# Attention on eight cores: the second chunk's blocks held in reverse order, one product per level for both chunks' inverses

## The diff under test

The tokens 128 to 255 of every sequence reach the kernel with their eight blocks of 16 in reverse order. A reordered view of keys, queries and the read-out weights turns them back where the order of time matters. At each level the lower-left factor of one chunk and the mirrored one of the other fill complementary halves of one 128x128 matrix `W`, which GpSimd makes with one addition for each sequence. One product gives both chunks' `Z`, a second gives both off-diagonal parts. The last level is done in the same way, as a third full level. Products over 256 columns that take the second chunk in its turned view are split into products over 128 columns. The transposed blocks go to DRAM in four transfers of a quarter of the blocks each. The table `AT` is replaced as a whole.

```diff
+        def turned(ap):
+            return ap.rearrange("p (b r) -> p b r", r=BLK)[:, ::-1, :]
+        def straight(ap):
+            return ap.rearrange("p (b r) -> p b r", r=BLK)
+        def alternate(pair, w, late):
+            return bass.AP(pair.tensor, pair.offset + (P if late else 0),
+                           [pair.ap[0], [2 * w, P // 2 // w], [w - P if late else P + w, 2], [1, w]])
+        def inverses(u, p):
+            return N[u % R2][:, 2 * p:2 * p + 2, :].rearrange("p j c -> p (j c)")
...
-        LEVELS = 2
+        LEVELS = 3
...
-                for dram, src in ((N_dram, Xb), (M_dram, XbT)):
-                    sp.dma_start(diagonal(dram), src[:, :, :]).then_inc(s_Xo, 16)
+                sp.dma_start(diagonal(N_dram), Xb[:, :, :]).then_inc(s_Xo, 16)
+                sp.wait_ge(s_X, 2 * u + 2)
+                for p in range(CH):
+                    for t in range(NT):
+                        at = (NT * p + t) * NB + t
+                        sp.dma_start(early_diagonal(M_dram, p, t), XbT[at:at + NB - 1:2, :, :]).then_inc(s_XTo, 16)
...
+            def joined_decays(u):
+                for b, p in batches(u):
+                    s = slot(b, R2)
+                    pool.wait_ge(s_U, NT * (b + 1))
+                    if u:
+                        pool.wait_ge(s_Zp[LEVELS - 1], b - CH + 1)
+                    pool.tensor_tensor(straight(W[p][:, :]), turned(U[s][:, P:T]), turned(U[s][:, T:T + P]), ALU.add
+                                       ).then_inc(s_W, 1)
...
-                        act.copy(Z[p][:, :, :], h[p][:, 0:2 * P]).then_inc(s_Z[n], 1)
+                        act.copy(Z[p][:, :], h[p][:, 2 * P:3 * P]).then_inc(s_Z[n], 1)
...
-            def Z_last_out(u):
-            def N_last_out(u):
...
                         dve.copy_predicated(
-                            columns(N[u % R2][:, 2 * p:2 * p + 2, :].rearrange("p j c -> p (j c)"), w, 1),
-                            pairs[:, n, :].bitcast(I32).rearrange("p (b c) -> p b c", c=w),
-                            columns(h[p][:, 2 * P:4 * P], w, 1)).then_inc(s_N[n], 1)
+                            alternate(inverses(u, p), w, True),
+                            pairs[:, n, :].bitcast(I32).rearrange("p (i j c) -> p i j c", j=2, c=w),
+                            h[p][:, 3 * P:4 * P].rearrange("p (i j c) -> p i j c", j=2, c=w)).then_inc(s_N[n], 1)
...
             def gram(u):
-                    pe.matmul(f0[p][:, 0:T], kT[p][:, 0:P], kT[p][:, :], start=True, stop=True)
-                    pe.matmul(f0[p][:, T:T + P], kT[p][:, P:T], kT[p][:, P:T], start=True, stop=True).then_inc(s_G, 1)
+                    pe.matmul(f0[p][:, 0:P], kT[p][:, 0:P], kT[p][:, 0:P], start=True, stop=True)
+                    pe.matmul(f0[p][:, P:T], kT[p][:, 0:P], turned(kT[p][:, P:T]), start=True, stop=True)
+                    pe.matmul(f0[p][:, T:T + P], kT[p][:, P:T], turned(kT[p][:, P:T]), start=True,
+                              stop=True).then_inc(s_G, 1)
...
             def values_queries(u):
-                    pe.matmul(f1[p][:, T:2 * T], vT[s][:, 0:P], qT[s][:, :], start=True, stop=True).then_inc(s_B0p, 1)
+                    pe.matmul(f1[p][:, T:T + P], vT[s][:, 0:P], qT[s][:, 0:P], start=True, stop=True)
+                    pe.matmul(f1[p][:, T + P:2 * T], vT[s][:, 0:P], turned(qT[s][:, P:T]), start=True,
+                              stop=True).then_inc(s_B0p, 1)
...
             def half_product(n):
-                        for j, c in ((0, slice(0, P)), (1, slice(T, T + P))):
-                            last = pe.matmul(h[p][:, j * P:(j + 1) * P], U[s][:, c], M[u % R2][:, 2 * p + j, :],
-                                             start=True, stop=True)
+                        pe.matmul(h[p][:, 2 * P:3 * P], W[p][:, :], M[u % R2][:, p, :], start=True,
+                                  stop=True).then_inc(s_Zp[n], 1)
...
             def off_diagonal(n):
-                        for j in range(NT):
-                            last = pe.matmul(h[p][:, (2 + j) * P:(3 + j) * P], Z[p][:, j, :], N[u % R2][:, 2 * p + j, :],
-                                             start=True, stop=True)
+                        pe.matmul(h[p][:, 3 * P:4 * P], Z[p][:, :], alternate(inverses(u, p), w, True), start=True,
+                                  stop=True).then_inc(s_Np[n], 1)
...
-            def half_product_last(u):
-            def off_diagonal_last(u):
...
             def read_out(u):
-                    pe.matmul(h[p][:, 0:T], kn[s][:, 0, :], Pm[p][:, 0:T], start=True, stop=False)
-                    pe.matmul(h[p][:, P:T], kn[s][:, 1, :], Pm[p][:, T:T + P], start=False,
+                    pe.matmul(h[p][:, 0:P], kn[s][:, 0, :], Pm[p][:, 0:P], start=True, stop=True)
+                    pe.matmul(h[p][:, P:T], kn[s][:, 0, :], turned(Pm[p][:, P:T]), start=True, stop=False)
+                    pe.matmul(h[p][:, P:T], kn[s][:, 1, :], turned(Pm[p][:, T:T + P]), start=False,
                               stop=True).then_inc(s_op, 1)
```

More of the change, by code:

```diff
@@ L56, in phase_attention @@
     PITCH = NB * (BLK * P + BLK)
+    TURNED = NB * (BLK * T - BLK)
     ident, peak = K.ident, K.peak
@@ L63, in phase_attention @@
     R3 = 3
-    AT = {"load_x": 0, "load_xT": 90, "stats0": 1248, "rstd0": 1531, "rrow": 2480, "xnT": 2882, "xbo": 4100,
[3 rows of a table removed]
-           "invert": 5759, "inverse_out": 6878, "inverse_in": 6970, "Zp": [7911, 8402, 8698],
[3 rows of a table removed]
-           "load_ctx": 7321, "cxm": 8536, "cxc": 8574, "ctr": 9134, "cT": 9178, "tr": 9508,
[3 rows of a table removed]
-           "load_w": 5, "kept": 4103, "quantise": 4192,
-           "jp": [5403, 5623, 5843, 6063, 6283, 6503, 6723, 6943, 7163, 7383, 7603, 7823, 8043, 8263, 8483, 8703, 8923, 9143],
-           "je": [5513, 5733, 5953, 6173, 6393, 6613, 6833, 7053, 7273, 7493, 7713, 7933, 8153, 8373, 8593, 8813, 9033, 9253]}
+    AT = {"load_x": 1251, "load_xT": 3250, "stats0": 30, "rstd0": 1435, "rrow": 1751, "xnT": 1883,
+          "xbo": 7132, "kabp": 2543, "kab": 2471, "ab": 1948, "ss": 1874, "arow": 2838, "rk": 3951,
+          "kn": 2509, "qgp": 2641, "qg": 2221, "vp": 3668, "vT": 2498, "ktr": 3441, "kT": 2241, "G": 3750,
+          "D": 2697, "U": 3113, "B0p": 3836, "B0": 3010, "U_out": 6006, "blocks_in": 6157, "W": 6011,
+          "invert": 4854, "inverse_out": 7112, "inverse_in": 7143, "Zp": [5912, 7069, 7134],
+          "Z": [5312, 5708, 6513], "Np": [6713, 7085, 7544], "N": [6191, 6934, 7039], "NT": [6975, 7100],
+          "M": [5655, 6374], "A0p": 7677, "A0": 6534, "B1p": 7717, "B1": 6564, "A1p": 7729, "P": 7326,
+          "op": 7751, "oT": 7593, "wop": 7776, "x1": 7611, "load_ctx": 7674, "cxm": 5651, "cxc": 7254,
[3 rows of a table added]
+          "kept": 3524, "quantise": 2477,
+          "jp": [4611, 4904, 5006, 5065, 5122, 5169, 5384, 6133, 6768, 6779, 7066, 7082, 7871, 7914, 8053, 10617, 10620, 16714],
+          "je": [4027, 4163, 4610, 5117, 5254, 5290, 5295, 5653, 5681, 7253, 7627, 9421, 10115, 10406, 10697, 11179, 11704, 20169]}
     PERIOD = 2938
@@ L148, in phase_attention @@
         N = ring(R2, "N", [P, 2 * CH, P])
-        M = ring(R2, "M", [P, 2 * CH, P])
-        Z = ring(CH, "Z", [P, NT, P])
+        M = ring(R2, "M", [P, CH, P])
+        W = ring(CH, "W", [P, P])
+        Z = ring(CH, "Z", [P, P])
         A0 = ring(CH, "A0", [P, P])
@@ L192, in diagonal, with turned_diagonal, turned_rows, early_diagonal @@
                     .rearrange("b (r c) -> b r c", c=P)[:, :, 0:BLK])
+        def turned_diagonal(dram):
+            return bass.AP(dram.tensor, dram.offset + (NB - 1) * BLK, [[TURNED // NB, 2 * CH * NB], [T, BLK], [1, BLK]])
+        def turned_rows(dram, p):
+            return bass.AP(dram.tensor, dram.offset + NT * p * TURNED, [[T, P], [TURNED, NT], [1, P]])
+        def early_diagonal(dram, p, t):
+            return bass.AP(dram.tensor, dram.offset + p * PITCH + t * (PITCH // NB),
+                           [[2 * (PITCH // NB), NB // 2], [P, BLK], [1, BLK]])
         s_w = sem("weights")
@@ L207, in phase_attention @@
         s_Xo = sem("inverse_out")
+        s_XTo = sem("turned_inverse_out")
         s_Ni = sems(R2, "inverse_in")
+        s_Mi = sems(R2, "turned_inverse_in")
         s_x2o = sems(CH * RX, "x2_stored")
@@ L238, in phase_attention @@
         s_X = sem("inverse_blocks")
[L239 to L244, removed]
+        s_W = sem("W")
+        s_Zp = [sem(f"Z_product{n}") for n in range(LEVELS)]
+        s_Z = [sem(f"Z{n}") for n in range(LEVELS)]
+        s_Np = [sem(f"N_product{n}") for n in range(LEVELS)]
+        s_N = [sem(f"N{n}") for n in range(LEVELS)]
+        s_NT = [sem(f"N_turned{n}") for n in range(LEVELS - 1)]
+        s_M = [sem(f"M{n}") for n in range(LEVELS - 1)]
         s_A0p = sem("A0_product")
@@ L360, in blocks_in @@
                 if u:
-                    sp.wait_ge(s_Xo, 32 * u)
+                    sp.wait_ge(s_Xo, 16 * u)
                 for dst in (Gb, Xb):
```

(106 more changed lines are left out.)

30 lines of the change are left out of this document (14 added, 16 removed), and 12 rows, old and new, of the table AT.

## What the kernel has to compute

```python
def step(S, inp):
    q_t, k_t, v_t, a_t, b_t, g_t = inp
    Sk = jnp.einsum('bij,bj->bi', S, k_t)
    a = a_t[:, :, None]
    b = b_t[:, :, None]
    S_new = a * (S - b * (Sk[:, :, None] * k_t[:, None, :])) + b * (v_t[:, :, None] * k_t[:, None, :])
    o = jnp.einsum('bi,bij->bj', q_t, S_new) * g_t
    return (S_new, o)
```

## Where the time went without the edit

| | before |
|---|---|
| time, median of 3 runs | 1777.65 us |
| span of the profiled execution (slowest core) | 1763.3 us |
| instructions of that core | 31677 |
| spans of the eight cores | 1750.9 to 1763.3 us |
| PE busy | 1550.0 us (88%) |
| PEld busy | 1197.6 us (68%) |
| DVE busy | 1234.0 us (70%) |
| ACT busy | 956.3 us (54%) |
| POOL busy | 802.1 us (45%) |

### Profiler output for the unedited kernel

The page is one execution under the profiler, slowest core; times in us unless marked ns, Lnnn a source line. Parts: engine busy times, 40 slices in busy tenths (PEclk is TensorE's granted clock), DMA queues, the critical chain, the costliest instruction groups (busy, mean ns, idle before and its releaser), DMA issues. The chain is left out here.

```text
span 1763.3 us, 31677 instructions; the slowest of 8 cores (1750.9 to 1763.3 us)
## 1 busy us (share of the span) xinstructions
PE 1550.0 (88%) x10042; PEld 1197.6 (68%) x10042; DVE 1234.0 (70%) x3532; ACT 956.3 (54%) x2471; POOL 802.1 (45%) x1672
## 2 busy tenths in 40 slices
PE   6799999999999999999999959999558888876776
PEld 5588888888888888888888734444236666653565
DVE  4367777777777666767675458999747767753997
ACT  3355555555555565655555548898514554443442
POOL 3556465656565655556564336676431211110121
PEclk9899999999999999999999969999769999997898
DMA  5344343433232323232331136222200201001000
GB/s 146 76 122 132 101 121 96 108 84 99 83 99 80 103 79 105 76 106 76 94 89 49 42 117 194 84 78 67 67 28 7 55 7 55 13 7 39 21 28 30
DMA packets 222101, 135.01 MB, mean 77 GB/s; under 512 B 76104, under 2 KB 220656, under 8 KB 221936
## 3 DMA queue, kind: packets, MB, share of 16 engines
q1 hardware_dynamic: 220272, 132.14, 26.9%
q10 hardware_dynamic: 1664, 0.86, 0.2%
HBM read 92.58 MB, written 40.37 MB: 75 GB/s over the span
## 5 line engine op out<-in xcount | busy, mean ns | idle before, releaser
L1007 PE MATMUL a_f<-a_xT,a_Wqgv 128*128 128x256 f32 x768 | 179.3, 383 | 0.1
L449 POOL TENSOR_TENSOR a_rstd<-a_mv,a_lneps 128x4 f32<-128x4 f32 x96 | 19.2, 200 | 312.2 <-DVE a_mv L750 311.4
L1007 PEld LDWEIGHTS a_f<-a_xT,a_Wqgv 128*128 128x128 f32 x768 | 141.3, 191 | 23.1 <-issue 6.3
L742 DVE BATCH_NORM_STATS2 a_stats<-a_x 128x6 f32<-128x256 f32 x384 | 134.1, 411 | 9.0 <-DMA a_x<-in_x 9.0
L488 POOL TENSOR_TENSOR a_Xb<-a_Xb,a_outer 32x14 f32<-32x14 f32 (+6 forms) x448 | 114.2, 255 | 35.1
L484 POOL TENSOR_TENSOR a_outer<-a_Xb,a_Gb 32x14 f32<-32x14 f32 (+6 forms) x448 | 112.3, 251 | 35.3
L1450 PE MATMUL b_g<-b_xT,k_wg 128*128 128x512 bf16 (+1 forms) x384 | 115.8, 383 | 13.4 <-DVE b_h L1410 12.6
L1410 DVE SCALAR_TENSOR_TENSOR b_h<-b_u,b_su,b_si 128x512 f32<-128x512 f32 (+1 forms) x128 | 92.8, 740 | 33.7 <-ACT b_si L1363 29.5
L1397 DVE TENSOR_REDUCE b_parts<-b_h 128x1 f32<-128x1024 f32 x96 | 115.6, 1206 | 0.0
L1450 PE MATMUL b_u<-b_xT,k_wu 128*128 128x512 bf16 (+1 forms) x384 | 115.1, 381 | 0.0
L1325 POOL TENSOR_TENSOR b_h<-b_upp,b_sip 128x512 f32<-128x512 f32 x64 | 81.3, 1270 | 68.8 <-PE b_t L1429 38.7
(11 more groups left out here) (354 smaller groups left out, 4339.4 us busy)
## 6 DMA issues: line engine op xcount, KB each, us to landing
a_x<-in_x SPq DMA_DIRECT2D x64, 256.0 KB, 4.0
a_xT<-in_xT SPq DMA_DIRECT2D x64, 256.0 KB, 4.7
xn_scratch<-a_xno SPq DMA_DIRECT2D x64, 256.0 KB, 2.3
b_x<-xn_scratch SPq DMA_DIRECT2D x32, 512.0 KB, 3.8
a_U_rows<-a_U SPq DMA_DIRECT2D x64, 128.0 KB, 1.8
a_N<-a_N_rows SPq DMA_DIRECT2D x32, 256.0 KB, 2.9
a_M<-a_M_rows SPq DMA_DIRECT2D x32, 256.0 KB, 3.4
h_scratch<-b_h SPq DMA_DIRECT2D x8, 768.0 KB, 6.7
```

Source lines behind the costliest of these rows:

```text
L742: dve.bn_stats(stats[n][p][:, t, :], x[s][:, t, :]).then_inc(s_st[n], 1)
L1007: last = pe.matmul(bank[:, at:at + T], Wqgv[:, m, k, :], xT[s][:, k, :], start=k == 0, stop=k == ND - 1)
```

## Expected

TensorE was taken to bound the attention stage. Per sequence, 1.42 us saved less 0.35 us for splits gave 1.07 us, over 64 sequences 68 us; 6 us was taken off for waits, giving 1716 us, range 1695 to 1745.

## On the chip

New time over old: 1.011, so slower.

The changed kernel takes 1798.5 us (median; the fastest run 1792.7), the kernel before 1779.1 us beside it on the same chip. The ratio of the two is 1.011, with a 95% interval of 1.0076 to 1.0144: 1.1% slower.

A forecast was written before the change was run, and what follows sets the result against it.

The forecast's parts named there:

- TensorE sets the pace of the attention stage: Steady attention stage: TensorE is busy 197.44 of 200 us, so work leaving its list leaves the time if other engines keep up.
- The price of idle: Attention stage: 6 us taken off the saving for engines coming closer and TensorE idling more under the new order of issue.
- The products removed: Attention levels, each sequence: products of 2.17 and 0.87 us go, six 128x128 products of 1.62 us come; 1.42 us less.
- Busy over count: Pricing of TensorE's six new 128x128 products in each sequence: about 0.27 us each, 1.62 us together.
- The splits: Three TensorE products over 256 columns become two over 128 each: 0.05 to 0.17 us per split, about 0.35 us a sequence.
- Reversed views are free on TensorE: TensorE's products reading reversed views of 16 columns: taken to cost nothing extra, with no profile row showing it.
- the later stages and the drain stay as they are: The attention stage's end, TensorE busy 30.04 of 50 us at clock 0.73, and all later stages: no change.
- VectorE and GpSimd have room: Attention stage: VectorE gains one masked copy and GpSimd one addition for each sequence; both have over 20% free.
- The way to the other side: New order or slower reversed views starve TensorE, 3 us idle for each of 32 units: about 1806 us; chance of slower 0.08.

## Afterwards

### Why the prediction missed

The prediction said 1716 us and faster; it is 1798.5 us and 1.1% slower (ratio to the kernel before 1.011). The attention stage is 32 units of two sequences. "The new order" is the table of issue that came with the change, "the old order" the one of the kernel before. Point by point:

- *TensorE sets the pace of the attention stage, so what leaves its list leaves the time.* This is the step that failed. TensorE was busy 98.7% of the stage before. Each engine issues in a fixed order, so a chain of work that leaves TensorE, goes through other engines and comes back to it has a length of its own. In the old order these chains came back in time: the load of `M`, the transposed block inverses, was issued 8.4 us before its product. The new order let two of them come back later than TensorE's list: the round trip of the block inverses (`U` to DRAM, inversion on GpSimd, `M` back: 23.6 us, plus 6.3 us until the next trip starts, 29.9 us), and, hidden behind it, the keys' decays. With the first level's product moved to stand right before the next unit's keys' product, the wait for `M` was gone, but TensorE waited 1.7 us a unit for the decays, and the ratio was 1.0199.
- **The main cause of the slowdown is the new order of issue.** Put on the old products alone, it made the kernel before 2.2% slower (ratio 1.0219, 1.0175 to 1.0263). The new products took 1.011 in the new order and 0.989 (0.9818 to 0.9963), 1.1% faster than the kernel before, in the old order with one step moved, so that the last level's masked copy stood early enough on VectorE. The old order just as it was did not suit them either: 1.0132 (1.0092 to 1.0171), with a wait of 1.6 us a unit for that copy. With two steps of the new order moved, the first level's product and GpSimd's bias addition, the changed kernel went from 1.011 to 1.0043.
- *The price of idle.* The prediction took off 6 us for waits of the new order. In a unit at full clock TensorE waits 1.33 us for `M`, which takes back the whole net saving of 1.18 us (29.86 us a unit against 30.0). The rest fits the clock. Over 200 to 1000 us the granted clock was 0.95, 0.98, 0.98 and 0.96 in the four stretches, mean 0.97, where it had been 1.00. That is some 52 us at the lower level, 1.2 GHz, half of which, up to 26 us over 26 units, is lost. It fits the 30.9 us that the mean unit took on this, the slowest core. Another core waited for `M` just as long (25.7 against 25.0 us from 300 to 900 us) at a mean clock of 0.99 instead of 0.97, and took 30.4 us a unit; its span was 1767.4 us against 1791.0. In one unit traced closely the clock fell to 0.50 right behind a wait of 1.74 us; that the one brings the other was not tested by itself, and equal waits did not bring an equal clock.
- *The products removed: 1.42 us for each sequence.* Mis-sized by a factor of two. Between the starts of TensorE's steps, both kinds of products in the old order of issue (the new ones with the masked copy moved), the six product steps of a unit (two sequences) took 0.90, 0.89, 1.07, 1.11, 0.79 and 0.80 us before, 5.56 in all, and 0.44, 0.44, 0.74, 0.89, 0.84 and 0.88 with the new products, 4.23: 1.33 us a unit, where 2.84 were predicted. Levels two and three depend on each other through a copy on ScalarE or VectorE. The last level's two products and what follows them:

```profile
517.43 0.87 PE L1086 MATMUL a_h<-a_M,a_U 64*64 64x64 f32 x8
518.22 0.87 PE L1094 MATMUL a_h<-a_N,a_Z 64*64 64x64 f32 x8
519.02 1.13 PE L1102 MATMUL a_h<-a_B,a_N 128*128 128x256 f32 x4
```

```profile
594.64 0.71 PE L1095 MATMUL a_h<-a_M,a_W 128*128 128x128 f32 x4
595.48 0.71 PE L1107 MATMUL a_h<-a_N,a_Z 128*128 128x128 f32 x4
596.36 1.13 PE L1124 MATMUL a_h<-a_B,a_N 128*128 128x256 f32 x4 [0.16 <-DVE a_N L863]
```

  The first fence is the kernel before, the second the new products in the old order with the copy moved. In the latter, TensorE's weight load for the second product of levels two and three waits each time for the copy of the first (300 to 900 us):

```profile
PEld a_h L1107 <- ACT a_Z L686: 13.2, 41, 0.3
```

  Half of the records in a step save half of its time only while another step can fill in behind it (the first level: 0.90 to 0.44). In the chain of the last levels a step takes 0.74 to 0.89 us from start to start with four records of 128x128 or eight of 64x64, since product, copy and next product follow one another. "Busy over count" gave 0.27 us for a product (two records) because eight records stood in a row.
- *The splits add 0.35 us for each sequence.* Too much: 0.10, 0.03 and 0.02 us a unit for the keys' product, the values' product and the read-out, 0.08 us for each sequence. The net saving of TensorE's list is 1.33 - 0.15 = 1.18 us a unit, 38 us over 32 units, where 68 were predicted. 30.0 - 1.2 = 28.8 us a unit would be reached only without any new wait; the best run (new products, old order, copy moved) had 29.4 us, 0.68 of it a wait for the gate alpha from ScalarE.
- *Reversed views are free on TensorE, and the later stages and the drain stay as they are.* Right: 276 ns for a product with the view and 280 without, and 778 against 780 us behind the last load of `M`.
- *VectorE and GpSimd have room.* Right in sum, wrong in place. Both are under 80% busy, but the new order ran GpSimd's 2.5 us addition beside VectorE's four scalings of the keys, which then took 784 ns in the mean instead of 279: 2 us more on the chain to the decays. Moved away, they took 281 ns again.
- The way to the other side that was named, an order of issue that starves TensorE in every unit, with 1806 us, is what happened. Its chance was put far too low, as TensorE's 98.7% was read as room on all other engines.

Open: which order would let TensorE's saving through whole. The third chain (exponentials and squares on ScalarE behind GpSimd's `nms`, then alpha) was seen to take over in two runs (0.68 and 1.4 us a unit), but no run shortened it.

### What to carry to other kernels

A bottleneck at 98.7% says nothing of how far behind the next chain is. Before a fixed order of issue is replaced, follow each chain that leaves the busy engine and returns, and compare its length plus the work between its return and its next start with the period. Price a step of a dependent chain by the distance from start to start, not by busy time over count. And when a wait is removed and the time stays, look for the wait that it hid: here the decays hid behind `M`, and alpha behind the decays in one order and behind the copy into `N` in the other.

### What the runs showed of the hardware

- Four `TENSOR_SCALAR` of 128x128 f32 on VectorE, SBUF to SBUF, took 2.90 us beside two GpSimd additions of 128x512 (2.49 us), 0.87 us without them: the first two 1.29 and 1.30 us, the other two as without. GpSimd's additions kept their 1.26 us. The profile counts the blocked time as VectorE's busy time: over 300 to 900 us this group has 58.0 us after and 17.5 before.
- After two slices of 2 us in which TensorE was busy 1.49 and 0.26 us, the granted clock was 0.50 for about 7 us. The same waits did not always cost the same clock: two cores that waited 25.0 and 25.7 us for `M` in the same 600 us had mean clocks of 0.97 and 0.99.
